# Masked relation attention with a LayerNorm: the small norm and bound operations go from VectorE to GpSimd

## The chip, the cores and the metric

The kernel runs on one core of one Trainium2 chip. The metric is the device time of one execution, in microseconds (us). The engines are TensorE (PE; its weight loads are PEld), VectorE (DVE), ScalarE (ACT), GpSimd (POOL) and SyncE (SP, which here only issues DMAs). Each engine runs its own instruction stream in order; the streams meet at semaphores.

## The reference, cut to what matters

There are 16 batches of 1024 nodes with 256 features. The `adj` array holds only 0 and 1, so of five relations one matters: where `adj` is 1 the score of relation 0 counts, elsewhere the score is masked out.

```python
e_struct = jnp.einsum('bid,bjd,rd->bijr', hidden, hidden, a_rel)
tenc = jnp.cos(A_interval[..., None] * time_w)            # A_interval is adj
e = leaky_relu(e_struct + einsum('bijt,rt->bijr', tenc, t_rel), 0.2)
sel = take_along_axis(e, clip(adj - 1, 0, 4)[..., None], axis=-1)[..., 0]
alpha = softmax(where((adj >= 1) & (adj <= 5), sel, NEG), axis=-1)
x = layernorm(x + einsum('bij,bjd->bid', alpha, hidden))   # eps 1e-5, no weights
```

The LayerNorm needs one 1/sqrt per row, so 1024 per batch, which the kernel holds as a tile of 128 partitions by 8 columns.

## The kernel before, in words

A batch is cut into 8 tiles of 128 query rows, so there are 128 tiles q. Each engine runs a function `step(q)` for q from -14 on. `steps` writes out the first 16 tiles, then runs a hardware loop (`Fori`) of six turns with 16 tiles each (a pair of batches), then writes out the last 16. One turn of that loop is one pass over the code of `step(0)` to `step(15)`.

In its step q TensorE turns the scores of tile q+1 into columns and adds the mask (`transpose_scores`, L826 and L827), turns two tiles of x for a later batch every other step (L851), does the attention of tile q-1 (`attend`, 24 matmuls, L863), and multiplies scores of a batch that is 12 steps ahead (`multiply_scores`, L841). In step 5 of a batch it turns the running maximum of the next batch (`turn_maximum`, one matmul, L873), for which it waits on VectorE's `column_max` (L639). Two waits of `attend` matter here: `pT_lo_ready` (VectorE's L611) and, at the first tile of a batch, `x_lo_ready` for all 8 tiles of that batch (GpSimd's L417):

```python
until(pe, x_lo_ready, (q // TILES + 1) * TILES, loop, PAIR)
```

VectorE in step q inverts the softmax sum of tile q-2 (L647), adds x and sums the rows (L651), lowers x and the scores (L617, L620, L633), makes the low part of the probabilities (L611) and adds the mask of tile q+2 (L606). Between these, in steps 3 and 4 of a batch, stand the eleven Newton operations for 1/sqrt of the batch before and a twelfth for the shift (`normaliser`, L555 to L562 and L670), and in step 4 six operations that check bounds (`check_batch`, L689 to L701). The last batch has its own `normaliser_of_last`, in two parts, after the last tiles.

GpSimd in step q converts the adjacency of tile q+4 to bits (`convert`, L409; it waits until TensorE has turned tile q, whose buffer it takes), splits x of tile q+7 into a high and a low part (`split_x`, L415 and L417), and in steps 5, 6 and 7 applies the norm to 3, 3 and 2 tiles of the batch before (`apply_norm`, L423), which waits for `norm_ready`. `split_x(q+7)` in step 0 makes the last x_lo that the batch's first attention, one TensorE step later, waits for.

ScalarE turns scores into exponentials, makes the high parts, and sums the squares of tile q-3 (`row_squares`, L483), which the Newton operations wait for. SP issues all loads, the DMA transposes of the mask and the stores, in program order; a store waits for `applied`.

Order is set by hand, by the code of the `step` functions. Operations on one engine that depend on each other are also ordered by a semaphore wait.

Of the kernel before, what the change touches and what calls it, by code (L numbers as in the profile page):

```python
# [15 lines left out]
P = 128  # L16
# [25 lines left out]
PLACES = 7  # L42
# [53 lines left out]
def relation_attention(nc: bass.Bass, x: bass.AP, adj: bass.AP, a_rel: bass.AP, t_rel: bass.AP, time_w: bass.AP,  # L96
# [15 lines left out]
    with ExitStack() as ctx:  # L112
# [47 lines left out]
        good = sb("good", [P, TILES + 1])  # L160
        all_good = sb("all_good", [P, TILES + 1])
# [81 lines left out]
        good_step = sem("good_step")  # L243
        norm_step = sem("norm_step")
        norm_ready = sem("norm_ready")
        applied = sem("applied")
# [66 lines left out]
        def x_target(g, loop):  # L313

            if early(g, loop) and g // 2 % 2 == 1:
                return ps_o[:, 1, :].rearrange("p (k t i) -> p k t i", k=DC, t=2)
            return ps_x

# [77 lines left out]
        def _(pool):  # L396
# [23 lines left out]
            def apply_norm(g, loop, part=0):  # L420
                half, c = g // TILES % 2, g % TILES
                until_all(pool, loop, (norm_ready, g // TILES + 1 + part, 2))
                pool.tensor_scalar(y[:, half, c, :], y[:, half, c, :], rstd[:, half, c:c + 1], shift[:, half, c:c + 1],  # L423
                                   ALU.mult, ALU.add).then_inc(applied, 1)

            def step(q, loop):
# [14 lines left out]
            for c in POOL_APPLIES[1]:  # L441
                apply_norm(ALL - TILES + c, None, part=1)

        @block.scalar
        def _(act):
# [50 lines left out]
            def apply_last(part):  # L496
                act.wait_ge(norm_ready, B + part)
# [54 lines left out]
        def _(dve):  # L552
            def newton_rsqrt(k, result, value, tmp, scale=1.0 / D ** 3):
                if k == 0:
                    return dve.tensor_scalar(value, value, scale, EPS, ALU.mult, ALU.add)  # L555
                if k == 1:
                    return dve.tensor_scalar(result.bitcast(I32), value.bitcast(I32), -0.5, RSQRT_MAGIC, ALU.mult, ALU.add)
                if k % 3 == 2:
                    return dve.tensor_tensor(tmp, result, result, ALU.mult)
                if k % 3 == 0:  # L560
                    return dve.scalar_tensor_tensor(out=tmp, in0=tmp, scalar=-0.5, in1=value, op0=ALU.mult, op1=ALU.mult)  # L561
                return dve.scalar_tensor_tensor(out=result, in0=tmp, scalar=1.5, in1=result, op0=ALU.add, op1=ALU.mult)  # L562

            def parameters():
                dve.memset(ones[:], 1.0).then_inc(setup_step, 1)
                dve.memset(all_good[:], 1.0).then_inc(setup_step, 1)
# [74 lines left out]
            def batch_maximum(n, loop):  # L641
                until(dve, max_turned, n + 1, loop, 2)
# [12 lines left out]
            def normaliser(q, place, loop):  # L655

                k = (q % TILES - 3) * PLACES + place
                n = q // TILES - 1
                if not 0 <= k <= NEWTON_OPS or not present(n * TILES, loop) or n == B - 1:
                    return  # L660
                half = n % 2
                sums, var = row_sums[:, half * TILES:(half + 1) * TILES], squared[:, half, :]
                if k == 0:
                    until(dve, squared_ready, (n + 1) * TILES, loop, PAIR)
                else:
                    until(dve, norm_step, n * NEWTON_OPS + k, loop, 2 * NEWTON_OPS)
                if k < NEWTON_OPS:
                    newton_rsqrt(k, rstd[:, half, :], var, newton[:]).then_inc(norm_step, 1)
                else:
                    dve.scalar_tensor_tensor(out=shift[:, half, :], in0=sums, scalar=-1.0 / D, in1=rstd[:, half, :],  # L670
                                             op0=ALU.mult, op1=ALU.mult).then_inc(norm_ready, 1)

            def normaliser_of_last(part):
# [4 lines left out]
                for k in range(NEWTON_OPS):  # L678
                    newton_rsqrt(k, result, var, newton[:, first:last]).then_inc(norm_step, 1)
                    dve.wait_ge(norm_step, (B - 1 + part) * NEWTON_OPS + (k + 1))  # L680
                dve.scalar_tensor_tensor(out=shift[:, 1, first:last], in0=sums, scalar=-1.0 / D, in1=result,  # L681
                                         op0=ALU.mult, op1=ALU.mult).then_inc(norm_ready, 1)

            def check_batch(n, loop):

                half = n % 2
                batch_inv = inv[:, half * TILES:(half + 1) * TILES]
                until(dve, inv_ready, (n + 1) * TILES, loop, PAIR)
                dve.tensor_scalar(good[:, 0:TILES], batch_inv, INV_LOW, None, ALU.is_ge).then_inc(good_step, 1)  # L689
                dve.tensor_scalar(good[:, TILES:TILES + 1], neg_max[:, half:half + 1], -SCORE_LIMIT, None, ALU.is_ge).then_inc(good_step, 1)  # L690
                until(dve, good_step, 6 * n + 2, loop, 12)
                dve.scalar_tensor_tensor(out=good[:, 0:TILES], in0=batch_inv, scalar=INV_HIGH, in1=good[:, 0:TILES],
                                         op0=ALU.is_le, op1=ALU.mult).then_inc(good_step, 1)
                dve.scalar_tensor_tensor(out=good[:, TILES:TILES + 1], in0=neg_max[:, half:half + 1], scalar=SCORE_LIMIT,
                                         in1=good[:, TILES:TILES + 1], op0=ALU.is_le, op1=ALU.mult).then_inc(good_step, 1)
                until(dve, good_step, 6 * n + 4, loop, 12)
                until(dve, squared_ready, (n + 1) * TILES, loop, PAIR)
                dve.scalar_tensor_tensor(out=good[:, 0:TILES], in0=squared[:, half, :], scalar=SQUARES_LIMIT, in1=good[:, 0:TILES],
                                         op0=ALU.is_le, op1=ALU.mult).then_inc(good_step, 1)
                until(dve, good_step, 6 * n + 5, loop, 12)  # L700
                dve.tensor_tensor(all_good[:], all_good[:], good[:], ALU.min).then_inc(good_step, 1)  # L701

            def step(q, loop):
                if present(q - 2, loop):
                    invert(q - 2, loop)
                normaliser(q, 0, loop)
                if present(q - 2, loop):
                    add_x(q - 2, loop)
                normaliser(q, 1, loop)
# [4 lines left out]
                if q % TILES == 4 and present(q - 4 - TILES, loop):  # L714
                    check_batch(q // TILES - 1, loop)
                normaliser(q, 2, loop)
                if q % 2 == 1 and present(q - 1 + PREP, loop):
                    lower_xT(q - 1 + PREP, loop)
                normaliser(q, 3, loop)
                normaliser(q, 4, loop)  # L720
# [6 lines left out]
                normaliser(q, 5, loop)  # L727
                if present(q, loop):
                    lower_pT(q, loop)
                normaliser(q, 6, loop)  # L730
# [3 lines left out]
            def find_suspects():  # L734
                check_batch(B - 1, None)
                dve.wait_ge(good_step, 6 * B)
                dve.tensor_reduce(suspect[:, 0:1], all_good[:], AX_X, ALU.min).then_inc(suspect_step, 1)
                dve.wait_ge(suspect_step, 1)
                dve.tensor_scalar(suspect[:, 1:2], suspect[:, 0:1], -1.0, 1.0, ALU.mult, ALU.add).then_inc(suspect_ready, 1)
# [211 lines left out]
```

## Time and profile before

| | |
|---|---|
| median of 3 runs | 730.81 us (727.54 to 731.15) |
| profiled execution, its own time | 728.62 us |
| its span in the trace | 726.8 us |
| granted TensorE clock, mean | 0.992 |
| TensorE busy | 698.7 us, 96% |
| VectorE busy | 609.0 us, 84% |
| ScalarE busy | 529.4 us, 73% |
| GpSimd busy | 456.4 us, 63% |
| DMA, mean | 188 GB/s |

TensorE is busy in nearly all of the span, so the table alone says that little is to be had. A share is a mean over stages, though: what the other engines cost is seen in the few places where TensorE waits, and those are the start, the edges between turns of the loop, and the last batch.

### The profile page before, as it was taken

Reading aid. Unit: us, or ns where it says so; the run is one execution under the profiler, and the core shown is the slowest. Engines: PE = TensorE matmul, PEld = TensorE weight load, DVE = VectorE, ACT = ScalarE, POOL = GpSimd, SP = SyncE. Lnnn points to the kernel's source line nnn. Section 1 sums busy time; section 2 is a strip of 40 time slices with the busy share of each in tenths; the row PEclk is TensorE's granted clock in tenths of the full one; section 3 lists DMA queues with packets and bytes.
Section 4 is the critical chain, followed back from the end, with each engine's and each line's share of the span. In section 5 each row is a group of like instructions: output and inputs, shape, how many; then the busy total and the mean of one; then the engine's idle time right before and its main releaser. Section 6 shows DMA issues by size and latency. Waiting matters only on the chain.

```text
span 726.8 us, 18542 instructions
## 1 busy us (share of the span) xinstructions
PE 698.7 (96%) x5416; PEld 667.3 (92%) x5416; DVE 609.0 (84%) x1572; ACT 529.4 (73%) x1018; POOL 456.4 (63%) x514
## 2 busy tenths in 40 slices
PE   7799999999999999999999999999999999999794
PEld 7699999999999999999999999999999999999794
DVE  4787898888879988798887998798897988898674
ACT  5577787777777777777777777776877777777663
POOL 2656567594864768557583666747667385766940
PEclk9999999999999999999999999999999999999998
DMA  5976658487675866659476595756757477585612
GB/s 134 292 224 181 173 179 227 154 225 202 181 205 172 236 189 194 186 164 258 162 220 182 161 257 155 227 184 184 229 159 221 148 224 202 178 215 146 177 41 88
DMA packets 149756, 136.99 MB, mean 188 GB/s; under 512 B 84160, under 2 KB 133312, under 8 KB 149696
## 3 DMA queue, kind: packets, MB, share of 16 engines
q1 hardware_dynamic: 148384, 136.35, 64.2%
q8 instruction: 17, 0.28, 0.2%
q14 instruction: 43, 0.35, 0.1%
q10 hardware_dynamic: 1312, 0.01, 0.1%
HBM read 100.67 MB, written 16.78 MB: 162 GB/s over the span
## 4 chain that ended last, share of the span: by engine, by line
PE 69%; DVE 15%; issue 9%; POOL 3%; ACT 2%; DVEq 1%; DMA 0%; SPq 0%; ACTq 0%; POOLq 0%
PE ps_o L863 37%; PE ps_scores L841 21%; PE ps_sT L826 5%; DVE pT_lo L611 4%; DVE probs L606 3%; PE ps_x L851 3%; PE ps_sT L827 3%; DVE ax_lo L620 2%; DVE newton L561 1%; DVE leaky L633 1%; POOL y L423 1%; DVE y L651 1%; ACT pT_hi L457 1%; POOL x_hi L415 1%; POOL bits L409 1%
## 5 line engine op out<-in xcount | busy, mean ns | idle before, releaser
L863 PE MATMUL ps_o<-x_hi,pT_hi 128*128 128x258 f32 x1024 | 299.1, 292 | 6.9 <-POOL x_lo L417 3.9
L863 PE MATMUL ps_o<-x_hi,pT_lo 128*128 128x258 f32 x1024 | 290.5, 284 | 0.0
L863 PE MATMUL ps_o<-x_lo,pT_hi 128*128 128x258 f32 x1024 | 289.6, 283 | 0.0
L409 POOL TENSOR_SCALAR bits<-adj_rows 128x1024 bf16<-128x1024 int32 x128 | 136.7, 1068 | 187.4 <-PE ps_sT L827 152.5
L492 ACT ACTIVATE leaky<-ps_scores,steep_c 128x256 f32<-128x256 f32 (+2 forms) x192 | 111.7, 584 | 165.1 <-PE ps_scores L841 162.6
L863 PEld LDWEIGHTS ps_o<-x_hi,pT_hi 128*128 128x128 f32 x1024 | 194.4, 190 | 9.3 <-POOL x_lo L417 4.1
L863 PEld LDWEIGHTS ps_o<-x_lo,pT_hi 128*128 128x128 f32 x1024 | 195.0, 190 | 0.6
L863 PEld LDWEIGHTS ps_o<-x_hi,pT_lo 128*128 128x128 f32 x1024 | 194.1, 190 | 0.0
L611 DVE TENSOR_TENSOR pT_lo<-probs,pT_hi 128x1024 fp32r<-128x1024 f32 x128 | 181.9, 1421 | 10.4 <-ACT pT_hi L457 8.3
L457 ACT ACTIVATE pT_hi<-probs 128x1024 fp32r<-128x1024 f32 x128 | 134.6, 1051 | 14.8 <-PE ps_o L863 14.8
L841 PE MATMUL ps_scores<-xT_hi,ax_hi 128*128 128x384 f32 (+2 forms) x384 | 133.2, 347 | 4.6 <-DVE ax_lo L620 4.0
L417 POOL TENSOR_TENSOR x_lo<-x_rows,x_hi 128x256 fp32r<-128x256 f32 x128 | 129.8, 1014 | 10.7
L415 POOL TENSOR_SCALAR x_hi<-x_rows 128x256 fp32r<-128x256 f32 x128 | 106.9, 835 | 43.7 <-PE ps_o L863 30.3
L841 PE MATMUL ps_scores<-xT_hi,ax_lo 128*128 128x384 f32 (+2 forms) x384 | 132.0, 344 | 0.0
L841 PE MATMUL ps_scores<-xT_lo,ax_hi 128*128 128x384 f32 (+2 forms) x384 | 131.9, 344 | 0.0
L606 DVE TENSOR_TENSOR probs<-leaky,maskT 128x1024 f32<-128x1024 f32 (+7 forms) x128 | 109.1, 853 | 19.0 <-DMA maskT<-bits 4.0
L476 ACT ACTIVATE probs<-probs,neg_max 128x1024 f32<-128x1024 f32 (+7 forms) x128 | 98.9, 773 | 3.3 <-DVE probs L606 3.3
L423 POOL TENSOR_SCALAR y<-y,rstd,shift 128x256 f32<-128x256 f32 x123 | 86.6, 714 | 22.2 <-DVE shift L681 11.8
L826 PE MATMUL ps_sT<-ident,leaky 128*128 128x128 f32 x448 | 88.3, 278 | 0.0
L827 PE MATMUL ps_sT<-ident_bits,bits 128*128 128x128 bf16 x448 | 82.3, 219 | 0.0
L841 PEld LDWEIGHTS ps_scores<-xT_hi,ax_hi 128*128 128x128 f32 x384 | 72.5, 189 | 9.6 <-DVE ax_lo L620 5.7
L841 PEld LDWEIGHTS ps_scores<-xT_hi,ax_lo 128*128 128x128 f32 x384 | 72.5, 189 | 5.4
(78 smaller groups left out, 919.7 us busy)
## 6 DMA issues: line engine op xcount, KB each, us to landing
adj_rows<-in_adj_dram SPq DMA_DIRECT2D x128, 512.0 KB, 3.9
x_prep<-in_x_dram SPq DMA_DIRECT2D x64, 256.0 KB, 2.9
x_rows<-in_x_dram SPq DMA_DIRECT2D x64, 256.0 KB, 2.9
out_dram<-y SPq DMA_DIRECT2D x30, 512.0 KB, 3.5
maskT<-bits SPq DMA_TRANSPOSE x128, 2.9
out_dram<-y SPq DMA_DIRECT2D x1, 768.0 KB, 4.1
out_dram<-y SPq DMA_DIRECT2D x1, 256.0 KB, 4.2
a_cols<-in_L_gnn_a_rel_dram ACTq DMA_DIRECT2D x2, 2.5 KB, 3.5
```

The source lines that it names most:

```text
L409: pool.tensor_scalar(bits[:, j % BITS_SLOTS, :], adj_rows[:, j % ADJ_SLOTS, :], -1.0, MASKED, ALU.add, ALU.mult).then_inc(bits_ready, 1)
L415: pool.tensor_scalar(x_hi[:, half, c, 0:D], x_rows[:, g % PAIR, :], 1.0, 1.0, ALU.mult, ALU.mult).then_inc(x_hi_ready, 1)
L417: pool.tensor_tensor(x_lo[:, half, c, 0:D], x_rows[:, g % PAIR, :], x_hi[:, half, c, 0:D].bitcast(F32), ALU.subtract).then_inc(x_lo_ready, 1)
L457: act.activation(pT_hi[:, q % 2, :, :], probs[:, q % 2, :, :], ACT.Copy).then_inc(pT_hi_ready, 1)
L476: act.activation(probs[:, q % 2, c:TILES, :], probs[:, q % 2, c:TILES, :], ACT.Exp, bias=neg_max[:, half:half + 1], scale=1.0).then_inc(pr ...
L492: act.activation(blocks_of_row(half, row, column, count), ps_scores[:, score_bank(n), 0:count * P].rearrange("p (c i) -> p c i", i=P), ACT ...
L606: dve.tensor_tensor(probs[:, q % 2, c:TILES, :], blocks_of_column(half, c), maskT[:, q % MASK_SLOTS, c:TILES, :], ALU.add).then_inc(masked ...
L611: dve.tensor_tensor(pT_lo[:, q % 2, :, :], probs[:, q % 2, :, :], pT_hi[:, q % 2, :, :].bitcast(F32), ALU.subtract).then_inc(pT_lo_ready, 1)
L826: pe.matmul(ps_sT[:, a, :], block_at(half, c, a), ident[:], is_transpose=True, start=True, stop=False)
L827: last = pe.matmul(ps_sT[:, a, :], bits[:, q % BITS_SLOTS, a * P:(a + 1) * P], ident_bits[:], start=False, stop=True)
L841: last = pe.matmul(target, left[:, row, d, :], right[:, half, d, columns], start=(d == 0 and m == 0), stop=(d == DC - 1 and m == 2))
L863: last = pe.matmul(ps_o[:, q % 2, 0:DS], left[:, q % 2, a, :], right[:, half, a, :], start=(a == 0 and m == 0), stop=(a == TILES - 1 and m ...
```

## The change

The eleven Newton operations, the shift and the check leave VectorE's `step` and enter GpSimd's, for all batches but the last, whose `normaliser_of_last` stays on VectorE with semaphores of its own. [...] The check becomes 8 operations (clip, subtract, square, add up) in place of 6, and the check of the last batch stands at the very end of GpSimd's stream. VectorE's `batch_maximum` gets a wait for the check two batches back.

```diff
+NORM_OPS = 3 + 4 * NEWTON_STEPS
+NORMED = {3: (0, 5), 4: (5, NORM_OPS - 1)}
...
+            def pool_rsqrt(k, result, value, tmp):
+                if k == 0:
+                    return pool.tensor_scalar(value, value, 1.0 / D ** 3, EPS, ALU.mult, ALU.add)
+                if k == 1:
+                    return pool.tensor_scalar(result.bitcast(I32), value.bitcast(I32), -0.5, RSQRT_MAGIC, ALU.mult, ALU.add)
+                if k % 4 == 2:
+                    return pool.tensor_tensor(tmp, result, result, ALU.mult)
+                if k % 4 == 3:
+                    return pool.tensor_tensor(tmp, tmp, value, ALU.mult)
+                if k % 4 == 0:
+                    return pool.tensor_scalar(tmp, tmp, -0.5, 1.5, ALU.mult, ALU.add)
+                return pool.tensor_tensor(result, result, tmp, ALU.mult)
+
+            def normaliser(n, first, last, loop):
...
+                if first == 0:
+                    until_all(pool, loop, (squared_ready, (n + 1) * TILES, PAIR))
+                for k in range(first, last):
+                    if k > 0:
+                        until_all(pool, loop, (norm_step, n * NORM_OPS + k, 2 * NORM_OPS))
+                    pool_rsqrt(k, rstd[:, half, :], squared[:, half, :], newton[:]).then_inc(norm_step, 1)
...
             def step(q, loop):
                 if present(q + CONVERTED, loop):
                     convert(q + CONVERTED, loop)
                 if present(q + SPLIT, loop):
                     split_x(q + SPLIT, loop)
+                if q % TILES in NORMED and q // TILES < B and present(q - TILES, loop):
+                    normaliser(q // TILES - 1, *NORMED[q % TILES], loop)
+                if q % TILES == 4 and q // TILES < B and present(q - TILES, loop):
+                    check_batch(q // TILES - 1, loop)
                 for c in APPLIED[q % TILES]:
...
+            check_batch(B - 1, None)
...
             def batch_maximum(n, loop):
+                until(dve, check_step, 8 * (n - 1), loop, 16)
                 until(dve, max_turned, n + 1, loop, 2)
```

On GpSimd, step 4 of a batch in the last, written-out pair, and the step 5 behind it (bits is `convert`, x_hi and x_lo are `split_x`, y is `apply_norm`). Before:

```order
L409 TENSOR_SCALAR bits<-adj_rows 128x1024
L415 TENSOR_SCALAR x_hi<-x_rows 128x256
L417 TENSOR_TENSOR x_lo<-x_rows,x_hi 128x256
L409 TENSOR_SCALAR bits<-adj_rows 128x1024
L415 TENSOR_SCALAR x_hi<-x_rows 128x256
L417 TENSOR_TENSOR x_lo<-x_rows,x_hi 128x256
L423 TENSOR_SCALAR y<-y,rstd,shift 128x256 x3
```

The next `convert` follows the split at once there. In the changed kernel the same place on GpSimd, from the end of the norm on (shift is the norm's last value, bounded the check's clipped values):

```order
L470 TENSOR_TENSOR shift<-row_sums,rstd 128x8
L472 TENSOR_SCALAR shift<-shift 128x8
L479 TENSOR_SCALAR bounded<-inv 128x8
L480 TENSOR_SCALAR bounded<-squared 128x8
L481 TENSOR_SCALAR bounded<-neg_max 128x1
L483 TENSOR_TENSOR bounded<-bounded,inv 128x8
L484 TENSOR_TENSOR bounded<-bounded,squared 128x8
L485 TENSOR_TENSOR bounded<-bounded,neg_max 128x1
L487 TENSOR_TENSOR bounded<-bounded 128x17
L489 TENSOR_TENSOR out_of_bounds<-out_of_bounds,bounded 128x17
L426 TENSOR_SCALAR bits<-adj_rows 128x1024
L432 TENSOR_SCALAR x_hi<-x_rows 128x256
```

Ahead of these ten rows stand nine Newton operations, and ahead of them the split of step 4: 19 small operations now lie between one split and the next `convert`. Five more stand at the end of step 3.

On VectorE, in the loop, the middle of step 4 before (L633 is the leaky score, L611 pT_lo; the REGISTER_ALU rows set up a wait):

```order
L651 SCALAR_TENSOR_TENSOR y,row_sums<-ps_o,inv,x_rows 128x256
L285 REGISTER_ALU
L559 TENSOR_TENSOR newton<-rstd 128x8
L689 TENSOR_SCALAR good<-inv 128x8
L690 TENSOR_SCALAR good<-neg_max 128x1
L285 ISA
L692 SCALAR_TENSOR_TENSOR good<-inv,good 128x8
```

and the same place in the changed kernel (L711 is the old L651, L692 the old L633, L670 the old L611):

```order
L711 SCALAR_TENSOR_TENSOR y,row_sums<-ps_o,inv,x_rows 128x256
L301 REGISTER_ALU
L692 ISA leaky,maxes<-ps_scores,leaky 128x512
L692 ISA maxes 128x1
L291 REGISTER_ALU
L670 TENSOR_TENSOR pT_lo<-probs,pT_hi 128x1024
```

The leaky score now follows the sum of x at once. Listed in this way, without bare waits, one turn of the loop is 257 rows on VectorE before and 194 after, 91 and 174 on GpSimd, and 170 on ScalarE in both.

## Rows read from the trace of the kernel before

**Rows 1.** Waits of TensorE, whole span: us in total, times, longest.
```profile
PE ps_o L863 <- POOL x_lo L417: 3.9, 1, 3.9
PE ps_o L863 <- DVE pT_lo L611: 3.0, 5, 0.7
PE ps_o L873 <- DVE column_max L639: 2.4, 5, 0.5
```

**Rows 2.** Timeline, the maximum's turn in four batches: start, us, engine, line.
```profile
149.69 0.28 PE L873 MATMUL ps_o<-ident,column_max 128*128 128x128 f32 x1
...
192.50 0.28 PE L873 MATMUL ps_o<-ident,column_max 128*128 128x128 f32 x1
...
236.83 0.31 PE L873 MATMUL ps_o<-ident,column_max 128*128 128x128 f32 x1 [0.29 <-DVE column_max L639]
...
279.76 0.28 PE L873 MATMUL ps_o<-ident,column_max 128*128 128x128 f32 x1
```

**Rows 3.** Chain of waits at an edge of the loop: start, us, what.
```profile
380.48 0.07 DVEq L304
380.55 4.07 issue
384.73 0.18 DVE inv L647
```

**Rows 4.** Timeline of ScalarE: its first operation behind the same edge.
```profile
381.22 0.58 ACT L492 ACTIVATE leaky<-ps_scores,steep_c 128x384 f32<-128x384 f32 x1 [0.87 <-PE ps_scores L841]
```

**Rows 5.** Timeline of GpSimd, batch before the last, steps 3 to 8.
```profile
656.15 1.58 POOL L417 TENSOR_TENSOR x_lo<-x_rows,x_hi 128x256 fp32r<-128x256 f32 x1
660.71 1.05 POOL L409 TENSOR_SCALAR bits<-adj_rows 128x1024 bf16<-128x1024 int32 x1 [2.97 <-DMA maskT<-bits]
661.71 1.45 POOL L415 TENSOR_SCALAR x_hi<-x_rows 128x256 fp32r<-128x256 f32 x1
663.25 0.90 POOL L417 TENSOR_TENSOR x_lo<-x_rows,x_hi 128x256 fp32r<-128x256 f32 x1
665.88 1.05 POOL L409 TENSOR_SCALAR bits<-adj_rows 128x1024 bf16<-128x1024 int32 x1 [1.74 <-PE ps_sT L827]
...
686.62 0.64 POOL L417 TENSOR_TENSOR x_lo<-x_rows,x_hi 128x256 fp32r<-128x256 f32 x1
```

**Rows 6.** Chain of waits behind that split.
```profile
687.31 4.62 PE ps_o L863 x24
```

**Rows 7.** VectorE by line and shape: busy us, mean ns, idle before.
```profile
L561 DVE SCALAR_TENSOR_TENSOR newton<-newton,squared 128x8 f32<-128x8 f32 x45 | 14.8, 329 | 0.1
```

**Rows 8.** Timeline of GpSimd in the first 13 us.
```profile
0.26 0.10 POOL L940 MEMSET const-float32-0.0<- 128x1 f32 x1 [0.26 <-issue]
...
1.59 0.30 POOL L402 TENSOR_SCALAR ident_bits<-ident 128x128 bf16<-128x128 f32 x1
...
11.79 0.40 POOL L415 TENSOR_SCALAR x_hi<-x_rows 128x256 fp32r<-128x256 f32 x1
```

**Rows 9.** The page: GpSimd's `convert`, busy, mean ns, idle before.
```profile
L409 POOL TENSOR_SCALAR bits<-adj_rows 128x1024 bf16<-128x1024 int32 x128 | 136.7, 1068 | 187.4 <-PE ps_sT L827 152.5
```

**Rows 10.** Inside the loop: a batch's last split, and its first attention in the chain.
```profile
336.44 1.49 POOL L417 TENSOR_TENSOR x_lo<-x_rows,x_hi 128x256 fp32r<-128x256 f32 x1
...
343.88 2.94 PE ps_o L863 x24
```

**Rows 11.** Timeline, step 4 on GpSimd to VectorE's maximum of the next batch.
```profile
358.97 0.89 POOL L417 TENSOR_TENSOR x_lo<-x_rows,x_hi 128x256 fp32r<-128x256 f32 x1
...
370.95 0.29 DVE L643 TENSOR_REDUCE neg_max<-ps_o 128x1 f32<-128x128 f32 x1
```

**Rows 12.** Timeline of the end: last norm on GpSimd, the check's end, the flag.
```profile
720.64 0.56 POOL L423 TENSOR_SCALAR y<-y,rstd,shift 128x256 f32<-128x256 f32 x1 [2.58 <-DVE shift L681]
...
721.65 0.16 DVE L737 TENSOR_REDUCE suspect<-all_good 128x1 f32<-128x9 f32 x1
...
722.28 0.15 DVE L800 CAST flag<-ps_x 1x1 int32<-1x1 f32 x1 [0.28 <-PE ps_x L925]
```

More of the change, by code:

```diff
@@ L317, in x_target, with newton_rsqrt @@
             return ps_x
+        def newton_rsqrt(engine, k, result, value, tmp, scale=1.0 / D ** 3):
+            if k == 0:
+                return engine.tensor_scalar(value, value, scale, EPS, ALU.mult, ALU.add)
+            if k == 1:
+                return engine.tensor_scalar(result.bitcast(I32), value.bitcast(I32), -0.5, RSQRT_MAGIC, ALU.mult, ALU.add)
+            if k % 3 == 2:
+                return engine.tensor_tensor(tmp, result, result, ALU.mult)
+            if k % 3 == 0:
+                return engine.scalar_tensor_tensor(out=tmp, in0=tmp, scalar=-0.5, in1=value, op0=ALU.mult, op1=ALU.mult)
+            return engine.scalar_tensor_tensor(out=result, in0=tmp, scalar=1.5, in1=result, op0=ALU.add, op1=ALU.mult)
         def present(index, loop):
@@ new lines, in normaliser @@
+            def normaliser(n, first, last, loop):
+                half = n % 2
+                if first == 0:
[4 more added lines that the diff above has]
+                    pool_rsqrt(k, rstd[:, half, :], squared[:, half, :], newton[:]).then_inc(norm_step, 1)
+                if last == NORM_OPS - 1:
+                    until_all(pool, loop, (norm_step, (n + 1) * NORM_OPS - 1, 2 * NORM_OPS))
+                    pool.tensor_tensor(shift[:, half, :], row_sums[:, half * TILES:(half + 1) * TILES], rstd[:, half, :], ALU.mult).then_inc(norm_step, 1)
+                    until_all(pool, loop, (norm_step, (n + 1) * NORM_OPS, 2 * NORM_OPS))
+                    pool.tensor_scalar(shift[:, half, :], shift[:, half, :], -1.0 / D, None, ALU.mult).then_inc(norm_ready, 1)
@@ L496, in apply_last @@
             def apply_last(part):
-                act.wait_ge(norm_ready, B + part)
+                act.wait_ge(last_norm_ready, 1 + part)
                 for c in ACT_APPLIES[part]:
@@ L552, in _ @@
         def _(dve):
[L553 to L562, printed above, removed]
             def parameters():
                 dve.memset(ones[:], 1.0).then_inc(setup_step, 1)
-                dve.memset(all_good[:], 1.0).then_inc(setup_step, 1)
+                dve.memset(out_of_bounds[:], 0.0).then_inc(setup_step, 1)
                 for r in range(R):
@@ L653, in add_x @@
                                          accum_out=row_sums[:, q % PAIR:q % PAIR + 1]).then_inc(y_ready, 1)
[L655 to L671, printed above, removed]
             def normaliser_of_last(part):
@@ L678, in normaliser_of_last @@
                 for k in range(NEWTON_OPS):
-                    newton_rsqrt(k, result, var, newton[:, first:last]).then_inc(norm_step, 1)
-                    dve.wait_ge(norm_step, (B - 1 + part) * NEWTON_OPS + (k + 1))
+                    newton_rsqrt(dve, k, result, var, newton_last[:, first:last]).then_inc(last_step, 1)
+                    dve.wait_ge(last_step, part * NEWTON_OPS + (k + 1))
                 dve.scalar_tensor_tensor(out=shift[:, 1, first:last], in0=sums, scalar=-1.0 / D, in1=result,
[L682 to L701, printed above, removed]
+                                         op0=ALU.mult, op1=ALU.mult).then_inc(last_norm_ready, 1)
             def step(q, loop):
@@ L734, in find_suspects @@
             def find_suspects():
[L735 to L737 removed]
+                dve.wait_ge(check_step, 8 * B)
+                dve.tensor_reduce(suspect[:, 0:1], out_of_bounds[:], AX_X, ALU.add).then_inc(suspect_step, 1)
                 dve.wait_ge(suspect_step, 1)
[L739 removed]
+                dve.tensor_scalar(suspect[:, 1:2], suspect[:, 0:1], 0.0, None, ALU.not_equal).then_inc(suspect_ready, 1)
             def general():
```

43 lines of the change are left out of this document (28 added, 15 removed).

## Prediction

> **What bounds the kernel now.** I read the waits of TensorE first, since the table has it busy 96% of the span and only what it still waits for can be won. Four kinds matter [rows 1]: 3.0 us for `pT_lo` in five waits, 2.4 us for `column_max` in five, 3.9 us for one `x_lo` of GpSimd, and waits of the start and the very end that the change doesn't reach.
>
> Five is the number of edges between the six turns of the hardware loop. So next the timeline: TensorE turns the maximum once per batch, and the distance between two of these is a batch's time [rows 2]. Written out, a batch takes 192.50 - 149.69 = 42.81 us, with the Newton operations on VectorE in it. The batch that holds a loop edge takes 236.83 - 192.50 = 44.33, the next 279.76 - 236.83 = 42.93. Against 2 x 42.81 a pair with an edge loses 87.26 - 85.62 = 1.64 us, and five of them 8.2 us. That is more than the 5.4 us of the two wait rows, as a wait row leaves out the slower first matmul behind it; the distance between starts is what the run pays.
>
> Then the chain of waits at an edge [rows 3]: VectorE takes the loop's branch at 380.55 and issues its next instruction 4.07 us later. From there it is late, first for `pT_lo` and then, through steps 3 and 4 with their small operations, for `column_max`. ScalarE comes over the same edge with 0.87 us idle, and that is a wait for TensorE's scores [rows 4]. The kernel is thus bound by TensorE, except at five edges, where VectorE's code sets it back, and in the last batch but one, where GpSimd does. In that place GpSimd runs without a gap from 665.88 to 686.62 + 0.64 = 687.26 [rows 5], and TensorE starts the batch's attention at 687.31 [rows 6].
>
> **What leaves VectorE.** 18 operations per batch, 12 for the norm and 6 for the check. A Newton operation there averages 0.329 us [rows 7], so the norm and check weigh at most 18 x 0.329 = 5.9 us per batch. In written-out batches this is hidden behind TensorE (42.81 us with them), so it is worth nothing. Behind an edge it is what keeps VectorE late until `column_max`, so that wait goes: 2.4 us by the wait rows, up to the 8.2 less the 3.0 of `pT_lo`.
>
> The second effect is the edge itself. A gap between a branch and the next instruction, with no semaphore in it, goes with the length of the loop's code: VectorE's 257 rows show it, ScalarE's 170 don't. The change leaves VectorE 194 rows, nearer to ScalarE's, so I take it that the gap goes, and with it the whole 8.2 us. The ends are 2.4 us (the gap stays) and 8.2 us. Once VectorE is on time nothing else is late: the waits show no other engine in those batches.
>
> The Trainium skill states the mechanism ("Runtime: NRT & Kernel Launch", Instruction fetch mechanics): instructions come in blocks, and a taken branch whose target isn't among the few held must fetch it first. The gap agrees; by the block size there VectorE's shorter loop could still straddle too many blocks, which is the second case below.
>
> **What GpSimd gets.** 24 operations per batch on 8 columns or about as few. No row shows such an operation on GpSimd. Below it stands a memset of one column at 0.10 us, above it a tensor_scalar of 128 columns at 0.30; 256 columns take 0.40 [rows 8]. From 256 and 128 the slope is 0.10 us per 128 columns, and carried on to 8 columns it gives 0.30 - 0.094 = 0.21 us; I take 0.20, midway. An operation that waits for the one before starts 0.09 us after its end (661.71 + 1.45 = 663.16, next start 663.25) [rows 5].
>
> Five of the 24 stand at the end of step 3: 5 x 0.29 = 1.5 us, in the 2.97 us that GpSimd idles there after 656.15 + 1.58 = 657.73 [rows 5]. They wait for ScalarE's squares of the batch; there are 1.5 us to spare.
>
> The other 19 stand between the split of step 4 and the `convert` of step 5. Eleven of the norm in a chain: 11 x 0.29 = 3.2 us. Eight of the check in four stages: 8 x 0.20 + 4 x 0.09 = 2.0 us. Sum 5.2 us; with 0.10 per operation 3.3, with 0.30 per operation 7.1. Part is covered in the last batch but one: the split ends at 663.25 + 0.90 = 664.15 and `convert` starts at 665.88, so 1.73 us [rows 5]. That leaves 3.5 us (1.5 to 5.3). VectorE's operations with two inputs in SBUF and GpSimd's hold each other up: the x_hi at 661.71 took 1.45 against 0.40 alone [rows 5, 8]. One such meeting, 1.05 us, falls into 5 us of small operations, since VectorE makes one `pT_lo` per step; I take 1.0 (0, if the same operation would have held up the next one anyway, to 2.1 for two). So the chain to 687.26 gets 4.5 us longer (1.5 to 7.4). Behind that `convert` stand two splits, eight applies, and the last `x_lo`, and TensorE waits for that one already; all of the 4.5 us lands on the end.
>
> The Trainium skill gives a rule that speaks against the move ("GPSIMD Engine Reference", Performance versus the Vector engine): elementwise work is roughly twice as slow on GpSimd as on VectorE. Twice VectorE's mean would be an estimate of 0.66 us per operation, above what the start's rows show for 16 times the columns; it is the fourth case.
>
> **Inside the loop** the same 19 operations are pushed into waiting. GpSimd idles 187.4 us ahead of its 128 `convert`s, 1.46 each [rows 9], so the five of steps 5 to 9 hand back 7.3 us, more than 5.2 + 1.0. What is left in between is covered by the lead of the last split: x_lo ends at 336.44 + 1.49 = 337.93, its attention starts at 343.88, 5.95 us later [rows 10]. Cost nothing; if that cover went, TensorE would wait in 14 batches. The norm's values come no later than from VectorE. The new wait of `batch_maximum` for the check: the split of step 4 ends at 359.86, plus 6.2 is 366.1, and the maximum runs at 370.95 [rows 11]. In a turn that no longer starts late VectorE comes up to 4 us earlier, at 366.9, still behind 366.1. Behind that wait would queue a leaky score and `pT_lo`. I take zero; where the 19 and a meeting need 8.1 the check ends at 368.0 and VectorE waits 1.1 us a batch, which TensorE would feel only as far as VectorE has no idle time left.
>
> **The end.** The last check follows GpSimd's last norm, 720.64 + 0.56 = 721.20, and takes 2.0: 723.2 in place of 721.65, so the flag comes 1.6 us later, near 724.0. The span ends at 726.8 with the last store, so this is hidden, and costs from nothing to 1 us [rows 12].
>
> **The sum.** The profiled execution took 728.62 us (span 726.8, 1.8 around it). 728.6 - 8.2 + 4.5 = 724.9. The median of the runs stands 2.2 us above that execution, inside a spread of 3.6 us, so beside the median I forecast 727.1 us, 0.5% less. About 0.5%, 3.65 us, is what a measurement of this kernel tells from no change.
>
> **The cases.**
>
> 1. Forecast, chance 0.58: the edges are won, the last batch but one pays. 727.1, its own range 724 to 730 from the 1.5 and 7.4.
> 2. VectorE's edge gap stays, 0.14. For it: 194 rows are still more than 170. Then 2.4 us are won and 4.5 lost: 732.9; with up to 5.2 won it is 730.1.
> 3. GpSimd's small operations are nearly free, 0.10: 0.10 us each and no meeting. 730.8 - 8.2 + 1.5 = 724.1. Against it: they form a chain of sixteen.
> 4. GpSimd becomes the bound, 0.10: slower. The place is the same last `x_lo`. Gain and loss are equal when the 19 take 8.2 + 1.73 - 1.0 = 8.9 us, 0.47 each with its gap; at 0.66 they take 12.5, the loss is 11.8, and the time 730.8 + 3.6 = 734.4. From about (7.3 + 5.95) / 19 = 0.70 on, each batch in the loop waits as well, 14 times what exceeds it.
> 5. GpSimd's own loop, grown from 91 to 174 rows, gets the edge gap, 0.08. 4.1 us per edge, partly behind the 5.95 us lead: 0 to 1 us of five edges, 727 to 732.
>
> Faster by over 0.5%: half of case 1, all of case 3, some of 5, 0.42. Within: the rest of case 1, most of 2 and 5, 0.45. Slower: case 4 and the ends of 2 and 5, 0.13. The range goes from below case 3, 723, to above case 2, 733, and leaves out case 4.
>
> **What would show it.** In the changed kernel's trace: VectorE's first operation of a turn without the 4 us in front; batches of 42.8 us all through; no `pT_lo` and `column_max` rows in TensorE's waits; its wait for `x_lo` grown from 3.9 to about 8.4 us; GpSimd's small operations 0.29 us apart. It is wrong if the batch with an edge still takes 44 us, if that `x_lo` wait hasn't grown, or if `x_lo` waits appear in the loop.

## The result and the profile after

The changed kernel takes 722.0 us (median of 4 runs, 721.32 to 723.94), the kernel before 730.6 us in the same comparison (727.54 to 731.15). The ratio is 0.9895 with an interval of 0.9861 to 0.9929: about 1% faster. The forecast was 727.1 us with a range of 723 to 733; the sign was right, the time lies 1.0 us below the range. The profiled execution took 723.94 us, span 722.2, and is the longest of the four.

The edges first. The maximum's turn in the same four batches as [rows 2] (timeline: start, us, engine, line):

```profile
151.58 0.28 PE L886 MATMUL ps_o<-ident,column_max 128*128 128x128 f32 x1
194.38 0.28 PE L886 MATMUL ps_o<-ident,column_max 128*128 128x128 f32 x1
237.20 0.28 PE L886 MATMUL ps_o<-ident,column_max 128*128 128x128 f32 x1
280.00 0.28 PE L886 MATMUL ps_o<-ident,column_max 128*128 128x128 f32 x1
```

Every batch now takes 42.8 us, those with an edge too. VectorE at an edge, where [rows 3] had 4.07 us of issue between branch and reciprocal, has no idle time in its timeline:

```profile
379.37 1.24 DVE L665 TENSOR_TENSOR probs<-leaky,maskT 128x896 f32<-128x896 f32 x1
380.52 0.15 DVE L707 RECIPROCAL inv<-ps_o 128x1 f32<-128x1 f32 x1
```

TensorE's waits (us in total, times, longest) have no `pT_lo` and no `column_max` any more; of [rows 1] the `x_lo` is left, and it has grown:

```profile
PE ps_o L876 <- POOL x_lo L434: 6.2, 1, 6.2
```

GpSimd in the batch before the last (timeline; compare [rows 5]). Shown are the last split of step 4, the begin and the ends of norm and check, the `convert` behind them, the applies, and the last `x_lo`:

```profile
656.75 0.84 POOL L434 TENSOR_TENSOR x_lo<-x_rows,x_hi 128x256 fp32r<-128x256 f32 x1
657.55 0.20 POOL L457 TENSOR_TENSOR rstd<-rstd,newton 128x8 f32<-128x8 f32 x1
657.83 0.20 POOL L452 TENSOR_TENSOR newton<-rstd 128x8 f32<-128x8 f32 x1
...
660.39 1.10 POOL L472 TENSOR_SCALAR shift<-shift 128x8 f32<-128x8 f32 x1
661.57 0.48 POOL L479 TENSOR_SCALAR bounded<-inv 128x8 f32<-128x8 f32 x1
...
663.68 1.08 POOL L489 TENSOR_TENSOR out_of_bounds<-out_of_bounds,bounded 128x17 f32<-128x17 f32 x1
664.73 1.04 POOL L426 TENSOR_SCALAR bits<-adj_rows 128x1024 bf16<-128x1024 int32 x1
...
666.98 3.68 POOL L443 TENSOR_SCALAR y<-y,rstd,shift 128x256 f32<-128x256 f32 x3
...
673.61 3.44 POOL L443 TENSOR_SCALAR y<-y,rstd,shift 128x256 f32<-128x256 f32 x3
677.03 1.04 POOL L426 TENSOR_SCALAR bits<-adj_rows 128x1024 bf16<-128x1024 int32 x1
678.04 0.40 POOL L432 TENSOR_SCALAR x_hi<-x_rows 128x256 fp32r<-128x256 f32 x1
678.53 0.72 POOL L434 TENSOR_TENSOR x_lo<-x_rows,x_hi 128x256 fp32r<-128x256 f32 x1
679.24 1.10 POOL L443 TENSOR_SCALAR y<-y,rstd,shift 128x256 f32<-128x256 f32 x2
...
682.50 0.64 POOL L434 TENSOR_TENSOR x_lo<-x_rows,x_hi 128x256 fp32r<-128x256 f32 x1
```

A small operation lasts 0.20 us and the next one starts 0.28 us behind its start. The split of step 4 ends at 657.59 and the `convert` starts at 664.73, 7.1 us later, where the kernel before had 1.73: the `convert` is 5.4 us later. But from there to the end of the last `x_lo` it takes 683.14 - 664.73 = 18.4 us, and before it took 687.26 - 665.88 = 21.4. So 3.0 of the 5.4 us come back, and the wait grows by 2.3.

The account of the two profiled executions, stage by stage by starts on TensorE: up to the second maximum 66.0 us against 64.1, so 1.9 us lost (a stage whose code the change leaves alone; more on it below); ten batches inside the loop 428.1 against 436.4, 8.3 us won; the wait in the batch before the last 2.3 lost; from there to the end 722.2 - 683.2 = 39.0 against 726.8 - 687.31 = 39.5, 0.5 won. The stages between are equal. Sum: 4.6 us, the difference of the spans.

### The profile page after: what moved, and what is told of

Read it like the earlier page. It is cut to its first block, busy times and chain, and to the rows that moved or that the text cites. A ratio compares the mean times of both kernels' runs of the same rounds, so it can differ in the third digit from the quotient of the medians.

```text
span 722.2 us, 18911 instructions
## 1 busy us (share of the span) xinstructions
PE 697.2 (97%) x5416; PEld 668.7 (93%) x5416; DVE 569.7 (79%) x1296; ACT 528.9 (73%) x1018; POOL 579.6 (80%) x882
## 4 chain that ended last, share of the span: by engine, by line
PE 93%; DMA 3%; POOL 2%; DVE 1%; issue 1%; SPq 0%; ACT 0%; POOLq 0%; DVEq 0%
PE ps_o L876 51%; PE ps_scores L854 27%; PE ps_sT L839 7%; PE ps_x L864 4%; PE ps_sT L840 3%; DMA maskT<-bits 1%; POOL y L443 1%; DMA adj_rows<-in_adj_dram 1%; DMA x_prep<-in_x_dram 0%; POOL bits L426 0%; PE ps_o L886 0%; PE ps_o L829 0%; DVE ax_lo L679 0%; PE ps_o L864 0%; POOL x_hi L432 0%
## 5 line engine op out<-in xcount | busy, mean ns | idle before, releaser
L670 DVE TENSOR_TENSOR pT_lo<-probs,pT_hi 128x1024 fp32r<-128x1024 f32 x128 | 188.2, 1470 | 17.6 <-ACT pT_hi L527 10.9
L426 POOL TENSOR_SCALAR bits<-adj_rows 128x1024 bf16<-128x1024 int32 x128 | 136.4, 1066 | 60.3 <-PE ps_sT L840 46.9
L665 DVE TENSOR_TENSOR probs<-leaky,maskT 128x1024 f32<-128x1024 f32 (+7 forms) x128 | 106.6, 832 | 25.7 <-DMA maskT<-bits 8.9
L432 POOL TENSOR_SCALAR x_hi<-x_rows 128x256 fp32r<-128x256 f32 x128 | 112.3, 877 | 17.0 <-DMA x_rows<-in_x_dram 14.7
L443 POOL TENSOR_SCALAR y<-y,rstd,shift 128x256 f32<-128x256 f32 x123 | 108.4, 891 | 8.6 <-DVE shift L723 8.6
```

The costliest lines, as they stand in the source:

```text
L426: pool.tensor_scalar(bits[:, j % BITS_SLOTS, :], adj_rows[:, j % ADJ_SLOTS, :], -1.0, MASKED, ALU.add, ALU.mult).then_inc(bits_ready, 1)
L432: pool.tensor_scalar(x_hi[:, half, c, 0:D], x_rows[:, g % PAIR, :], 1.0, 1.0, ALU.mult, ALU.mult).then_inc(x_hi_ready, 1)
L665: dve.tensor_tensor(probs[:, q % 2, c:TILES, :], blocks_of_column(half, c), maskT[:, q % MASK_SLOTS, c:TILES, :], ALU.add).then_inc(masked ...
L670: dve.tensor_tensor(pT_lo[:, q % 2, :, :], probs[:, q % 2, :, :], pT_hi[:, q % 2, :, :].bitcast(F32), ALU.subtract).then_inc(pT_lo_ready, 1)
```

## The experiments

Times are medians; each ratio is to the kernel before, run on the same chip in the same comparison (728.2 to 728.7 us there, over 7 to 13 runs). "The compiled loop" is the number of instructions of VectorE's or GpSimd's loop in the built program: for VectorE 339 before and 274 after, for GpSimd 165 and 288.

**Is it the gap or the late operations?** First, the changed kernel with instructions that do nothing, eight waits a step on a semaphore long reached, which build to 64 instructions a turn:

```diff
                 if present(q + 2, loop):
                     mask_scores(q + 2, loop)
+                if loop is not None:
+                    for _ in range(8):
+                        dve.wait_ge(ident_ready, 1)
```

> The changed kernel with 64 instructions more in VectorE's loop, satisfied semaphore waits that do no work (338 instructions in the compiled loop; 339 in the kernel before, 274 in the changed one). Theory A, the gap behind VectorE's branch goes with the length of its loop: about 4 us without an instruction come back behind the branch, a batch with an edge takes 44 us again, and the time rises by between 5.8 us (the gap alone, without the late norm and check) and 8.2 us, to 728 to 730. Rival B, the 18 operations of norm and check behind the edge are what set VectorE back: no gap of 4 us, every batch 42.8 us, time as the changed kernel's, 722.

Measured 722.8 us, ratio 0.9923 (0.9900 to 0.9945). Both theories missed: A had 728 to 730 us, B no gap. The gap is back, so it goes with the loop's length and not with the norm's operations; VectorE is idle behind the branch (timeline; the brackets give the idle time and what ended it):

```profile
376.74 1.24 DVE L665 TENSOR_TENSOR probs<-leaky,maskT 128x896 f32<-128x896 f32 x1
380.14 0.17 DVE L707 RECIPROCAL inv<-ps_o 128x1 f32<-128x1 f32 x1 [2.17 <-issue]
```

But it costs little. The turns of the maximum, two batches apart, are 277.10 - 191.12 = 85.98 us from each other, 0.36 over 2 x 42.81; the five edges together lose 1.8 us, not 8.2:

```profile
191.12 0.28 PE L889 MATMUL ps_o<-ident,column_max 128*128 128x128 f32 x1
234.30 0.28 PE L889 MATMUL ps_o<-ident,column_max 128*128 128x128 f32 x1
277.10 0.28 PE L889 MATMUL ps_o<-ident,column_max 128*128 128x128 f32 x1
```

The same with one wait a step, which builds to 15 instructions:

> The changed kernel with 15 instructions more in VectorE's loop, satisfied semaphore waits (289 in the compiled loop in place of 274). Theory A with a threshold (the loop either fits or doesn't): no gap, batches of 42.8 us, 722. Theory A without one (each instruction more costs a share of the gap, 15/65 of it): 0.9 us behind the branch. Rival B: 722 without a gap.

Measured 721.55, ratio 0.9893 (0.9871 to 0.9914): no gap (0.25 us), all batches 42.81. There is a threshold. The profile page's row of instruction transfers (queue, packets, MB, share) tells on which side a kernel lies; here the kernel before, the one with 64 more and the one with 15 more:

```profile
q14 instruction: 43, 0.35, 0.1%
```
```profile
q14 instruction: 44, 0.36, 0.2%
```
```profile
q14 instruction: 18, 0.15, 0.1%
```

The row isn't VectorE's alone: it reads 45 packets in the kernel further down whose GpSimd loop is padded.

Then each half of the change by itself. The norm on GpSimd and the check on VectorE, in the old `check_batch` (the first lines are from GpSimd's step, the last from VectorE's):

```diff
-                if q % TILES == 4 and q // TILES < B and present(q - TILES, loop):
-                    check_batch(q // TILES - 1, loop)
...
+                if q % TILES == 4 and present(q - 4 - TILES, loop):
+                    check_batch(q // TILES - 1, loop)
```

> Only the norm is on GpSimd, the check of the bounds is back on VectorE (294 instructions in VectorE's compiled loop). Theory A: 294 is nearer to 274 than to 339, no gap, batches with an edge at 42.8 us. In the last batch but one GpSimd has 8 small operations fewer ahead of its convert, 2.8 to 3.2 us; TensorE's wait for x_lo is between 3.9 (before) and 6.2 us (changed), about 5. Time 721 to 722. Rival B: 12 of the 18 operations are off VectorE, a third of the loss stays: 2.7 us, 724.

Measured 720.05, ratio 0.9882 (0.9861 to 0.9903): no gap, no edge loses anything, `x_lo` wait 4.2 us, where I had expected about 5 and 721 to 722. And the Newton operations on VectorE with the check on GpSimd (the old `normaliser` with its seven calls in VectorE's step, and GpSimd's check waiting for the first Newton operation):

> Only the check is on GpSimd, the Newton operations are back on VectorE (319 instructions in VectorE's compiled loop). Theory A: 319 is nearer to 339, the gap of 4 us stays, a batch with an edge takes about 44 us; GpSimd has 8 small operations more at its tail, x_lo wait 3.9 to 5 us. Time 729 to 732. Rival B: 6 of the 18 operations are off VectorE, a third of the 8.2 us is won: 728.

Measured 724.8, ratio 0.9951 (0.9934 to 0.9967), over 4 us below theory A's 729 to 732 and 3 below rival B's 728. The gap stayed, as the chain at an edge shows:

```profile
378.88 0.07 DVEq L309
378.95 4.22 issue
383.17 0.06 DVEq L309
```

An edge now costs 1.09 us (five: 5.1). Against the kernel before the gap is the same and the six operations of the check are gone; that alone is worth 8.3 - 5.1 = 3.2 us. So neither theory of mine was whole: gap and late operations work together. That made theory A2: the gap sets VectorE back, and the operations behind it take the time in which it would catch up. Its sharpest test leaves all 18 operations on VectorE and takes the branch away:

```diff
-            steps(dve, step, -PREP, ALL)
+            for q in range(-PREP, ALL):
+                step(q, None)
```

> The kernel before with VectorE's loop written out: all 18 operations per batch stay on VectorE, but it takes no branch; the other engines keep their loops. Theory A2 (the gap behind the branch sets VectorE back, and the late operations only keep it from catching up, so that neither costs anything without the other in front): batches of 42.8 us all through, no pT_lo and column_max waits of TensorE, x_lo wait 3.9 us as before; 728.7 - 8.2 = 720.5. Rival B (the late operations behind an edge are a loss by themselves): a batch that follows where the edge was still takes 43 to 44 us, 724 to 728. Rival F (straight code has to be fetched as well and stalls where it is read): pauses of some us spread over VectorE's rows, 728 or more.

Measured 718.98, ratio 0.9866 (0.9843 to 0.9888), 1.5 us below the expectation. Of the 8.8 us between the two spans in the traces (726.8 and 718.0) the edges are 8.3, the rest lies ahead of the second maximum and behind the loop. The edge is gone without moving an operation (two turns, then TensorE's wait):

```profile
192.15 0.28 PE L874 MATMUL ps_o<-ident,column_max 128*128 128x128 f32 x1
234.96 0.28 PE L874 MATMUL ps_o<-ident,column_max 128*128 128x128 f32 x1
```
```profile
PE ps_o L864 <- POOL x_lo L417: 3.9, 1, 3.9
```

One line of Python does what the change does at the edges, and leaves GpSimd alone.

Two more padded kernels were to give the price of a gap of 4 us with nothing late behind it: 96 instructions more (`range(12)`), and 64 more with the loop's start moved to where it is in the kernel before.

> The changed kernel with 96 instructions more in VectorE's loop, satisfied waits (370 in the compiled loop). With 64 more the gap was 2.8 us and an edge cost 0.36 us; with the Newton operations and a gap of 4.2 us it cost 1.05, with all 18 and 4.1 us it cost 1.64. Theory A2 (the gap is the cause, the late operations keep VectorE from catching up): the gap is 4 us or more, and an edge without these operations costs between 0.36 and 1.05 us; 723 to 726. Rival A (the gap's length alone decides): 1.6 us an edge as before, 729 or more.

> The changed kernel with 64 satisfied waits more in VectorE's loop, as in the first padded run, and 18 more ahead of the loop, so that the loop starts at the same place of VectorE's program as in the kernel before (instruction 258, 338 long; before 258 and 339). Theory A2: the gap is 4.1 us as in the kernel before, now with none of the 18 operations behind it, and an edge costs more than the 0.36 us of the 2.8 us gap and less than the 1.64 us of the kernel before; 723 to 727. If an edge costs 1.6 us again, the operations are no part of the loss and the gap's length alone decides: 730. If the gap stays at 2.8 us, the loop's place isn't what makes the difference of 1.3 us, and what does stays open.

The first took 725.2 (0.9961, 0.9947 to 0.9975), five edges lost 3.0 us, the gap was 2.7 to 3.0 us. The second took 725.6 (0.9952, 0.9935 to 0.9969), five edges lost 2.1 us at a gap of 2.7 to 3.0; the 36 waits ahead of its loop, built to 18 instructions, stand in the start, where the first maximum is turned 2.8 us later. Neither reached a gap of 4 us. All in one table, the gap as the issue time behind the branch and VectorE's idle time from the timeline:

| kernel | loop on VectorE | operations behind the edge | gap, us | VectorE idle, us | five edges lose, us |
|---|---|---|---|---|---|
| before | 339 | 18 | 4.07 | 3.03 | 8.3 |
| check on GpSimd | 319 | 12 | 4.22 | 3.17 | 5.1 |
| after, 96 more | 370 | 0 | 2.73 | 2.34 | 3.0 |
| after, 64 more, shifted | 338 | 0 | 2.70 | 2.12 | 2.1 |
| after, 64 more | 338 | 0 | 2.75 | 2.17 | 1.8 |
| norm on GpSimd | 294 | 6 | 0.26 | 0 | 0 |
| after | 274 | 0 | 0.25 | 0 | 0 |
| before, written out | none | 18 | none | 0 | 0 |

Without a gap the operations cost nothing, 6 or 18. At a gap of 4.1 to 4.2 us, 18 of them cost 3.2 us more than 12. The padded kernels aren't free of late work either: at nearly the same gap, 96 waits lose 3.0 us and 64 lose 1.8, so the price of a gap with nothing behind it may be lower still. Why the gap is 4.1 us with the Newton operations in the loop and 2.7 with waits in their stead stays open; the loop's place in the program isn't the reason.

**What GpSimd's loop would pay.** Its loop had grown from 165 to 288 instructions without a gap. The same 64 instructions, now in its step:

> The changed kernel with 64 instructions more in GpSimd's loop, satisfied semaphore waits (352 in the compiled loop in place of 288; VectorE's gap was there at 319 and not at 294). Theory A: GpSimd gets a gap of 3 to 4 us behind its branch at each of five edges. Its splits lead TensorE by 5.95 us, so TensorE waits nowhere: 722, at most 723. Rival: GpSimd has no idle time to catch up behind the edge as VectorE had none, and x_lo waits of up to 1.5 us appear at the edges: 724 to 730.

Measured 725.4, ratio 0.9961 (0.9949 to 0.9973): the rival. Its gap behind the branch is idle time of 1.43 us ahead of the `convert`, and `x_lo` waits stand at all five edges (timeline, then TensorE's waits):

```profile
382.65 1.04 POOL L426 TENSOR_SCALAR bits<-adj_rows 128x1024 bf16<-128x1024 int32 x1 [1.43 <-issue]
```
```profile
PE ps_o L879 <- POOL x_lo L434: 9.0, 6, 6.2
```

The lead of 5.95 us on which I had counted [rows 10] is gone in the changed kernel. There a batch's last split ends at 383.47 + 1.24 = 384.71, and its attention starts 0.58 us later (timeline of GpSimd, chain of TensorE):

```profile
383.47 1.24 POOL L434 TENSOR_TENSOR x_lo<-x_rows,x_hi 128x256 fp32r<-128x256 f32 x1
```
```profile
385.29 2.96 PE ps_o L876 x24
```

**The batch before the last.** To see what a small operation there is worth, the eight of one check were put behind the last `x_lo` (with a third column of `neg_max` for the last batch, and a wait that keeps `inv` until the check has read it); the lines stand behind `split_x` in GpSimd's step:

```diff
+                if loop is None and q == ALL - TILES:
+                    check_batch(B - 3, None)
```

> The changed kernel, with the check of one batch (the last but two) put behind GpSimd's last x_lo; the check had 3.2 us in front of the convert there. Theory C2 (VectorE's long operations and GpSimd hold each other up, and while GpSimd is late VectorE waits for its masks and holds it up less): the wait for x_lo falls by less than the 3.2 us, by 1 to 2.3, to between 3.9 and 5.2 us; 720 to 721. Rival (the small operations add up as my sum had it): it falls by all 3.2, to 3.0 us; 718.8 or less, with the slower attention behind the wait unchanged.

Measured 720.3, ratio 0.9886 (0.9861 to 0.9911); the wait is 4.2 us. 3.2 us of work and holds went, 2.0 us of wait: theory C2, and not the rival's 3.2. A wait also depends on when TensorE comes to it, though. From the 15th of the 16 turns of the maximum to the end of the last `x_lo` it is 679.91 - 620.49 = 59.4 us here and 683.14 - 622.48 = 60.7 in the changed kernel, so that `x_lo` comes only 1.2 us earlier; for the rest TensorE comes later to its wait (0.3 us go to a wait for `column_max`). By this measure too the parts don't add: the same stretch takes 687.26 - 628.90 = 58.4 us with neither part moved, 59.5 with the norm alone, 58.9 with the check alone, so 1.1 and 0.5 become 2.3. Then what else stands in that chain, the applies. They went to ScalarE in the last two batches, the batch before the last being the one that matters; the lines are in ScalarE's step:

```diff
+                if loop is None and ALL - PAIR <= q < ALL:
+                    for c in APPLIED[q % TILES]:
+                        apply_norm(q - q % TILES - TILES + c)
```

> The changed kernel, with the eight applies of the norm in the last batch but one moved from GpSimd to ScalarE. Theory C (GpSimd's run of work in that batch sets the end, and its applies are 8.2 us of it by the trace): TensorE's wait for x_lo goes from 6.2 us to nothing or near it, and the slower attention behind it (4.86 in place of 2.94 us) goes too; 722 - 6.2 - 1.9 = 714. Rival D (ScalarE or the mask's transposes, queued behind a store on SP, are late next): x_lo wait gone, but a new wait for pT_lo of 3 to 6 us in that batch; 718 to 721.

Measured 715.25, ratio 0.9815 (0.9790 to 0.9840): 1.2 us of the wait are left (expected: none), 1.2 us above the expectation.

```profile
PE ps_o L885 <- POOL x_lo L434: 1.2, 1, 1.2
```

**Both cures without the change.** VectorE's loop written out and the applies on ScalarE, norm and check where they were:

> The kernel before (norm and check on VectorE) with VectorE's loop written out, so without its gap, and in the last pair of batches the applies of the norm on ScalarE. Theory: the two losses that were found are gone together; batches of 42.8 us, x_lo wait from 3.9 us to nothing, and with it about 1.7 us of slower attention behind it: 719.0 - 3.9 - 1.7 = 713.4, below the 715.2 of the changed kernel with its applies on ScalarE, whose GpSimd still made TensorE wait 1.2 us. Rival: something else is late in that batch (the masks, queued on SP behind a store), 715 to 718.

Measured 714.8 (5 runs), ratio 0.9821 (0.9802 to 0.9839). No `x_lo` wait is left; 0.8 us for `pT_lo` in two waits took its place, so the rival's direction at a smaller price. It beats both kernels and is level with the changed kernel with its applies on ScalarE.

## Why the prediction missed, step by step

**The edges: right, and the size too.** Forecast 8.2 us, measured 8.3. That the gap behind the branch goes with the length of VectorE's loop was an assumption; the padded kernels show it. The Trainium skill ("Runtime: NRT & Kernel Launch", Instruction fetch mechanics) has a taken branch fetch its target unless that is among the few blocks held; the packets of the instruction queue agree (43 before, 18 after, 44 with the loop padded), at 0.35 MB / 43 = 8.1 KB each. What I had wrong is the other end: with the gap still there I put the gain at 2.4 to 5.2 us. A gap of 2.7 us with none of these operations behind it loses 1.8 to 3.0 us, which would be a gain of 5.3 us or more; the price of a bare gap of 4.1 us wasn't measured.

**The price of a small operation: right.** Forecast 0.29 us from start to start in a chain, measured 0.28; nineteen of them take some 5.1 us by themselves, where I had 5.2. They delay the `convert` by 5.4 us where I had 4.5, as two of VectorE's long operations met them (the `shift` at 1.10 us and the last check operation at 1.08 instead of 0.20) and I had counted one.

**"All of the 4.5 us lands on the end": the step that failed.** 2.3 us did, and the wrong term of the sum is the 1.0 us for holds. (A hold is the time by which an operation of GpSimd takes longer beside one of VectorE's long operations, `pT_lo` or the mask.) I had counted holds among the added operations alone, with 0 as the lower bound, and left the chain behind the `convert` as it was. In the kernel before, nine operations between `convert` and last `x_lo` took 0.7 to 1.0 us longer than alone, 8.4 us in sum; in the changed one six did, 5.4 in sum. These are the 3.0 us that come back.

Two of the three missing holds have only moved. Two `pT_lo` of VectorE around the `convert`, before and after (timeline):

```profile
666.55 1.45 DVE L611 TENSOR_TENSOR pT_lo<-probs,pT_hi 128x1024 fp32r<-128x1024 f32 x1
669.81 1.50 DVE L611 TENSOR_TENSOR pT_lo<-probs,pT_hi 128x1024 fp32r<-128x1024 f32 x1 [0.30 <-ACT pT_hi L457]
```
```profile
660.13 1.25 DVE L670 TENSOR_TENSOR pT_lo<-probs,pT_hi 128x1024 fp32r<-128x1024 f32 x1 [0.25 <-ACT pT_hi L527]
663.39 1.28 DVE L670 TENSOR_TENSOR pT_lo<-probs,pT_hi 128x1024 fp32r<-128x1024 f32 x1 [0.31 <-ACT pT_hi L527]
```

They are the same two, 6.42 us earlier, as the 15th maximum is (628.90 and 622.48). Before, they held up an `x_hi` and an apply behind the `convert`; now they hold up the shift and the last check operation ahead of it. So these two holds are no extra cost: it is the case that I had named for my lower bound of 0, and it came twice. The third comes behind the chain's end now, with a `pT_lo` at 682.75, because VectorE had run out of work: it waited 4.53 us for a mask (timeline of VectorE),

```profile
681.15 1.01 DVE L665 TENSOR_TENSOR probs<-leaky,maskT 128x768 f32<-128x768 f32 x1 [4.53 <-DMA maskT<-bits]
```

and in just that time, 676.62 to 681.15, the rows of GpSimd above are undisturbed: 1.04, 0.40, 0.72, and two applies in 1.10. The mask was late because SP issues its transpose behind a store that needs GpSimd's fourth apply, of about 675 us (timeline of SP):

```profile
675.03 0.41 SPq L368 DMA_DIRECT2D out_dram<-y  x1
675.48 0.51 SPq L353 DMA_DIRECT2D adj_rows<-in_adj_dram  x1
676.10 1.70 SPq L359 DMA_TRANSPOSE maskT<-bits  x1
```

With the check moved away, and in the kernel before, VectorE's mask wait of 4 us ends only behind the last `x_lo` (682.99 against 679.91, and 690.27 against 687.26), and the chain has nine holds. With both parts in front it has eight, two and six. So over the whole chain the holds fell by about 1.0 us where I had them rise by 1.0: 5.1 - 1.7 - 1.0 = 2.4, beside the 2.3 of the wait. A late GpSimd starves the engine that holds it up, and gets part of its delay back. With the applies on ScalarE, so that the store waits for GpSimd no longer, VectorE's mask waits in this batch sum to 0.4 us in place of 6.7; that bears out why the mask is late. That the hold goes with the mask is read from the traces; no run delayed the mask alone.

**The 2.2 us added to come beside the median: the second step that failed.** My sum stood at 724.9 against the profiled execution of 728.62, and I lifted it by 2.2 us because the median of three runs stood that much higher. Over 7 to 13 runs in each of the later comparisons that kernel's median is 728.2 to 728.7, about the profiled execution's time. With the tail as measured, 728.6 - 8.3 + 2.3 - 0.5 = 722.1, and the median is 722.0. One thing speaks for the lift: in the comparison of the result the kernel before stands at 730.6, over four runs of which three are those of the forecast, and taken as it is the gain there is 8.6 us, 2.1 more than the stages account for (8.3 - 2.3 + 0.5 = 6.5). The changed kernel has no later runs; its nearest kin, with 15 instructions more and no gap, took 721.55 beside 728.71, 7.2 us less. So the lift was most likely the error, but this isn't settled. The changed kernel's own profiled execution has the 1.9 us of its first batch on top; the later kernels' profiles, with the same code there (but for the one whose start has 36 waits more), turn the second maximum at 62.7 to 64.6 us, so I take this as scatter of the start.

**The cover in the loop: right in time, wrong in the reason.** No `x_lo` wait stands in the loop. But I wrote that the five later steps hand back all that the 19 operations take, which would have left the lead at 5.95 us; 0.58 is left. GpSimd's busy time rose by 579.6 - 456.4 = 123 us; 15 x 16 + 16 x 8 = 368 small operations of 0.20 are 74. The other 49 are operations that took longer, the small ones and the applies above all; I had put holds at one of 1.0 us per batch. Its idle time ahead of `convert`, 187.4 us in [rows 9], is down to 60.3:

```profile
L426 POOL TENSOR_SCALAR bits<-adj_rows 128x1024 bf16<-128x1024 int32 x128 | 136.4, 1066 | 60.3 <-PE ps_sT L840 46.9
```

**The rivals.** Case 2 (VectorE's gap stays) and case 5 (GpSimd gets one) did not happen, but case 5 was priced at 0 to 1 us; the padded GpSimd loop paid 3.7 us in five edges, because of the lost lead. Case 3 came out nearest in time (724.1) for a reason that is not its own: the operations are not cheap. Case 4 wanted 0.47 us per operation; the measured 0.28 rules it out. By the rule on GpSimd of the Trainium skill ("GPSIMD Engine Reference", Performance versus the Vector engine), twice VectorE's mean, the estimate was 0.66 us; at 8 columns the trace disagrees, 0.20 against VectorE's own 0.16 to 0.33.

**The end: right.** The flag's cast ends 720.35 - 709.94 = 10.4 us after the last tile's reciprocal, before 722.43 - 713.81 = 8.6: 1.8 us later (forecast 1.6), and hidden.

## What to carry to other kernels

Where an engine's loop has a gap of some us between its branch and its next instruction, with no semaphore in it, count that engine's instructions per turn and the packets of the instruction queue: writing the loop out for that engine alone took one line here and won as much as moving 24 operations. A move to another engine that has idle time is paid from that engine's lead, and from holds between the two; read the lead at the place where it is smallest, and recount the holds along the whole chain, inside the insertion and behind it: an operation that holds up the added work no longer holds up what stood there before. And lift a sum to a median only if the median comes from enough runs: 2.2 of the 5.1 us by which the forecast missed are a lift that rests on three.

## What the runs showed of the hardware that was not expected

- The gap has a threshold: none at 274, 289 and 294 instructions a turn on VectorE, 4.2 us at 319; none at 288 on GpSimd, and there at 352.
- Straight code has no such pauses: with VectorE's loop written out the row of instruction transfers shows 26 packets in place of 43, and the batches are 42.81 us all through.
- In the batch before the last, an operation of GpSimd that meets one of VectorE's long ones takes 0.7 to 1.05 us longer, also one that takes 0.20 us alone.
- A wait is paid twice: behind the 6.2 us wait for `x_lo` the attention took 4.86 us, at a granted clock of 0.60 in that stretch, and 2.94 us in the next tile. In this window table (stretch, length, busy time of PE, PEld, DVE, ACT and POOL, granted clock, DMA share, GB/s) 0.50 would be 1.2 GHz:

```profile
683.00:688.20 5.20, 5.00 (x28) 4.98 (x29) 2.15 (x3) 0.67 (x4) 3.14 (x3) 0.60 0.66 162
```
